# Softmax denominators of eight heads summed from GpSimd's key-tile sums, behind the second transfer of values

## The chip, the core and the metric

One core of a Trainium2 chip runs the whole program. The metric is the device time of one execution in microseconds (us). The engines are TensorE (PE in the profile, PEld its weight loads), VectorE (DVE), ScalarE (ACT), GpSimd (POOL) and the DMA queues, here almost all issued by SyncE (SP). Each engine executes its own instructions in order and waits for others on semaphores.

## What is computed

The reference is a block of three residual layers over 8 sequences of 256 positions and 128 channels: a mixture-of-experts attention, a delta-rule layer, and the same attention again. All inputs are fp32. The attention is what the change touches:

```python
x = x + 0.5 * attention(layernorm(x))       # 16 heads of 64, 8 experts, 2 chosen
x = x + delta_rule(layernorm(x))
x = x + 0.5 * attention(layernorm(x))

# attention, per sequence b and head h
q = x @ Wq[h].T ; k = x @ Wk[h].T
v = sum over the 2 chosen experts e of sigmoid(gate) * (x @ Wv[e].T)
probs = softmax(q @ k.T / 8)                # over 256 keys
attn = probs @ v
res = sum over the 2 chosen output experts e of attn @ Wo[e].T
```

A softmax needs, for every head and query, the sum of the exponentials over the 256 keys: the denominator.

## The kernel before

Each sequence goes through the attention in stages named norm, front (projections, gates, mixed values), attend (scores, exponentials, weighted values, denominators) and output (choice of output experts). The stages are pipelined over the sequences: one round holds the attend stage of one sequence, the front of the next and the output of the one before. `ATTEND_STEPS` is a list written by hand that fixes the order of all steps of a round, and each engine walks that list and issues its own part of each step. There are 16 rounds with an attend stage, 8 in each of the two attention layers. Twelve of them hold all three stages (called full rounds here). The first round of each layer has no output stage; the last of the first layer is interleaved with the delta-rule layer, and the last of the second (the closing round) has its own list, `CLOSING_STEPS`, and no front.

The steps that matter, in the order of a round:

- `("scores", c)`, c = 0 to 7: TensorE fills two PSUM banks with transposed scores of heads 2c and 2c+1 (two key tiles of 128 keys each), and ScalarE writes their exponentials to `PT` in SBUF. `PT` has eight slots, one for each head, two key tiles in each; heads 8 to 15 take the slots of heads 0 to 7 again.
- `"blocks"`: four GpSimd multiplications build `bdo` from `maskP`, which a DMA brings from `maskT` of the end of the round before.
- `("top", 0)` to `("top", 3)`: VectorE chooses two experts, in twelve instructions that each read 512 elements a partition; four read one tile and eight read two tiles of SBUF. The first nine (L895 to L905) run about beside the first and second `values`.
- `("values", g)`, g = 0 to 3, done by `attended(g)`: TensorE multiplies `PT` of four heads with `v` (32 instructions in the profile, bank 6), and then with `ones` (16 instructions, bank 7), which leaves the sums over keys of those heads in the bank named `den`. Every fp32 matmul stands as two instructions in the profile. ScalarE then reads bank 6 (`attn_out`), and only then may the next `("values", g)` write it.
- `"omix0"`: TensorE multiplies `bdo` with `aT`. `"pv1"`: one projection to expert values. `("qk", c)`: projections to queries and keys.

Half of TensorE's steps split the array in parts: `values` and the sums run in four parts of 32 columns (128*32 in the profile), `omix` in two of 64 (128*64), scores in two of 64 rows (64*128), projections over the whole array (128*128).

The functions that the change touches, and what calls them:

## Time and profile before

| | us |
|---|---|
| median of 3 runs | 1034.28 |
| lowest and highest | 1033.04, 1037.69 |
| profiled execution | 1038.52 |
| span of its instructions | 1036.8 |

The mean granted clock of TensorE in the profiled execution is 0.945 of full speed. The profiled execution took 4.2 us more than the median; 1.7 us of its time lie around the span. The rows of the profile that the prediction reads stand further below, in numbered groups.

### The profile page before, as it was taken

How to read it: one execution, taken by the hardware profiler on the slowest of the kernel's cores; microseconds unless marked ns; L12 is line 12 of the kernel's file. 1: busy time of each engine (PE TensorE's matmuls, PEld its weight loads, DVE VectorE, ACT ScalarE, POOL GpSimd, SP SyncE). 2: the span in 40 equal slices, each digit the busy share in tenths (PEclk: the TensorE clock that was granted, in tenths of full speed). 3: DMA queues.
4: the chain of work that ended last, by engine and by line, in shares of the span. 5: the costliest groups of instructions: out<-in, count | busy, mean ns of one | idle time of the engine just before them, and what ended most of it. 6: DMA issues, size and time to landing. Idle time of an engine off the chain costs nothing.

```text
span 1036.8 us, 37954 instructions
## 1 busy us (share of the span) xinstructions
PE 949.0 (92%) x16714; PEld 748.8 (72%) x16714; DVE 723.2 (70%) x1443; ACT 523.9 (51%) x1104; POOL 212.4 (20%) x243
## 2 busy tenths in 40 slices
PE   5699999999999886999999989789999999999993
PEld 3577878778777665777777777667777787787872
DVE  4778888978787744566656556467878778788723
ACT  3156665666656553333333333145656656666561
POOL 7302121321213213012222100011222212222121
PEclk9599999999999998999999989579999999999995
DMA  5000101101011000000000001001001011010101
GB/s 132 7 17 13 22 9 22 26 9 22 10 21 25 8 2 7 3 3 3 3 3 3 3 3 22 1 2 22 20 16 22 8 22 23 13 23 8 22 8 46
DMA packets 46273, 17.00 MB, mean 16 GB/s; under 512 B 36768, under 2 KB 46112, under 8 KB 46112
## 3 DMA queue, kind: packets, MB, share of 16 engines
q1 hardware_dynamic: 45296, 14.19, 7.0%
q8 instruction: 134, 2.20, 0.9%
q10 hardware_dynamic: 816, 0.39, 0.2%
q14 instruction: 27, 0.22, 0.1%
HBM read 3.04 MB, written 1.05 MB: 4 GB/s over the span
## 4 chain that ended last, share of the span: by engine, by line
PE 80%; DVE 11%; ACT 4%; issue 3%; DMA 1%; POOL 1%; SPq 0%; ACTq 0%; DVEq 0%
PE bank L1279 11%; PE bank L1259 9%; PE bank L1447 9%; PE bank L1329 7%; PE bank L1286 5%; PE bank L1248 4%; PE bank L1239 4%; PE bank L1352 3%; PE bank L1360 3%; PE bank L1232 3%; PE bank L1240 2%; PE bank L1241 2%; PE bank L1261 2%; DVE negm L929 2%; PE bank L1227 2%
## 5 line engine op out<-in xcount | busy, mean ns | idle before, releaser
L929 DVE TENSOR_REDUCE negm<-bank 128x2 f32<-128x512 f32 x256 | 164.4, 684 | 36.1 <-PE bank L1248 32.7
L1050 ACT ACTIVATE PT<-bank 128x512 f32<-128x512 f32 x256 | 137.7, 612 | 52.7 <-PE bank L1261 51.9
L699 POOL TENSOR_TENSOR bdo<-maskP,own 128x512 f32<-128x512 f32 x62 | 87.7, 1446 | 287.9 <-DMA maskP<-maskT 287.9
L923 DVE TENSOR_TENSOR qkl<-bank,qkh 128x512 fp32r<-128x512 f32 x128 | 86.4, 684 | 61.3 <-ACT qkh L1063 61.3
L1279 PE MATMUL bank<-PT,v 128*32 128x256 f32 x2048 | 128.0, 390 | 0.7 <-ACT attn L1058 0.7
L1063 ACT ACTIVATE qkh<-bank 128x512 fp32r<-128x512 f32 x128 | 75.4, 601 | 80.8 <-PE bank L1241 79.0
L1279 PEld LDWEIGHTS bank<-PT,v 128*32 128x32 f32 x2048 | 91.6, 166 | 30.6 <-issue 14.3
L1058 ACT ACTIVATE attn<-bank 128x256 f32<-128x256 f32 x128 | 70.8, 660 | 70.9 <-PE bank L1279 70.9
L692 POOL TENSOR_TENSOR bdv<-mixT,own_pair 128x256 f32<-128x256 f32 x64 | 46.8, 766 | 240.1 <-DVE mixT L918 240.0
L1239 PE MATMUL bank<-xTh,Wh 128*128 128x256 f32 x256 | 90.8, 355 | 3.7 <-DVE qkl L923 3.3
L1329 PE MATMUL bank<-pvT,bdv 32*32 32x64 f32 x4096 | 76.5, 225 | 3.5 <-issue 3.3
L1329 PEld LDWEIGHTS bank<-pvT,bdv 32*32 32x32 f32 x4096 | 65.8, 111 | 13.9 <-issue 8.1
L1240 PE MATMUL bank<-xTl,Wh 128*128 128x256 f32 x256 | 75.1, 293 | 0.0
L1241 PE MATMUL bank<-xTh,Wl 128*128 128x256 f32 x256 | 75.0, 293 | 0.0
L1259 PE MATMUL bank<-qkh 64*128 64x256 f32 x512 | 62.9, 320 | 10.8 <-ACT PT L1050 8.1
L1248 PE MATMUL bank<-qkh 64*128 64x256 f32 x512 | 64.5, 323 | 8.9 <-DVE negm L929 8.8
L1286 PE MATMUL bank<-PT,ones 128*32 128x256 f32 x1024 | 68.7, 384 | 1.7 <-ACT PT L1050 1.7
L1087 ACT ACTIVATE vm<-bank 128x512 f32<-128x512 f32 x64 | 38.2, 597 | 62.2 <-PE bank L1329 62.2
L1117 ACT ACTIVATE yT<-bank 64x256 f32<-64x256 f32 x128 | 51.5, 402 | 32.5 <-PE bank L1352 31.4
L1248 PEld LDWEIGHTS bank<-qkh 64*128 64x128 f32 x512 | 48.6, 198 | 25.8 <-issue 21.1
L1239 PEld LDWEIGHTS bank<-xTh,Wh 128*128 128x128 f32 x256 | 50.8, 199 | 20.2 <-issue 5.4
L1259 PEld LDWEIGHTS bank<-qkh 64*128 64x128 f32 x512 | 41.7, 185 | 29.6 <-issue 16.0
(214 smaller groups left out, 1881.2 us busy)
## 6 DMA issues: line engine op xcount, KB each, us to landing
pvT<-pv SPq DMA_DIRECT2D x256, 32.0 KB
maskP<-maskT SPq DMA_DIRECT2D x64, 32.0 KB, 1.8
x<-L_attn_hidden_states SPq DMA_DIRECT2D x1, 896.0 KB, 8.7
out<-x SPq DMA_DIRECT2D x1, 896.0 KB, 4.8
bdv<-L_ffn_Wq SPq DMA_DIRECT2D x1, 512.0 KB, 5.2
bdv<-L_ffn_Wk SPq DMA_DIRECT2D x1, 512.0 KB, 7.5
bdv<-L_ffn_Wv ACTq DMA_DIRECT2D x1, 256.0 KB, 5.9
bdv<-L_ffn_Wo SPq DMA_DIRECT2D x1, 256.0 KB, 8.0
```

Source lines behind the costliest of these rows:

```text
L699: pool.tensor_tensor(bdo[:, j:j + 8, :, :], maskP[:, :, j:j + 8].rearrange("p e l -> p l e").unsqueeze(2).to_broadcast([P, 8, 8, E]), own4 ...
L929: dve.tensor_reduce(negm[:, :, DH * (h % 2) + h // 2], bank[b][:, :].rearrange("p (n j) -> p n j", n=NT), X, ALU.max, negate=True).then_in ...
L1050: act.activation(PT[:, slot + a, :, :], read(f"ST{c}{a}")[:, :].rearrange("p (t i) -> p t i", t=NT), ACT.Exp, scale=DH ** -0.5).then_inc(f ...
L1239: pe.matmul(oa, Wh[:, h, :], xTh[:, :], start=True, stop=False)
L1240: pe.matmul(oa, Wh[:, h, :], xTl[:, :], start=False, stop=False)
L1241: last = pe.matmul(oa, Wl[:, h, :], xTh[:, :], start=False, stop=True)
L1248: last = [pe.matmul(o[a][:, L * t:L * t + L], qkh[heads(a), c, 0, P * t:P * t + P], qkh[heads(a), c, 1, :], start=True, stop=True) for a i ...
L1259: pe.matmul(o[a][:, L * t:L * t + L], keys[heads(a), c, 1, P * t:P * t + P], queries[heads(a), c, 0, :], start=keys is qkh and queries is ...
L1279: last = pe.matmul(o[32 * j:32 * j + 32, L * half:L * half + L], v[:, 32 * half:32 * half + 32, H * tj + h], PT[:, h % 8, tj, :], start=(t ...
L1286: last = pe.matmul(sums[32 * j:32 * j + 32, 0:L], ones[:, g, :], PT[:, (GH * g + j) % 8, tj, :], start=(g == 0 and tj == 0), stop=(g == NG ...
L1329: last = pe.matmul(o[r, DH * k:DH * k + DH], mix_rows[r, 8 * j + k, :, :].rearrange("p m h -> p (m h)"), pvT[r, 8 * j + k, :], start=True, ...
L1447: last = pe.matmul(o[r, CH * h:CH * h + CH], left, right, start=True, stop=True)
```

## The change

For heads 0 to 7 GpSimd adds the two key tiles of `PT` into a new tile `PS` (four additions a round, each of 512 elements a partition: two heads, 256 queries). TensorE no longer multiplies `ones` with `PT` inside `("values", 0)` and `("values", 1)`. In their place stands one step `"ones"` behind `"pv1"`, which multiplies `ones` with `PS` for both groups of heads: half of the matmuls that the two groups took before. Groups 2 and 3 stay as they were. The new waits are these: GpSimd's additions wait for the exponentials they read and for TensorE's reading of `PS` in the round before; TensorE's step `"ones"` waits for all four additions; ScalarE's exponentials of heads 8 to 15 wait for the addition that read their slot.

```diff
 ATTEND_STEPS = [("scores", 0), "v", ("scores", 1), "mT1", "blocks", "xT", ("scores", 2), "low", "aT", ("scores", 3), "gate", "pv0",
-                ("values", 0), ("top", 0), "omix0", ("top", 1), ("values", 1), "pv1", "pvT", ("top", 2), ("qk", 0), ("qk", 1),
+                ("values", 0), "add0", ("top", 0), "add1", "omix0", ("top", 1), ("values", 1), "pv1", "ones", "pvT", ("top", 2), ("qk", 0), ("qk", 1),
...
-CLOSING_STEPS = [("scores", 0), "v", ("scores", 1), "mT1", "blocks", ("scores", 2), "aT", ("scores", 3), ("values", 0), ("scores", 4),
-                 "omix0", ("scores", 5), ("values", 1), ("scores", 6), "omix1", ("scores", 7), ("values", 2), "res", ("values", 3),
+CLOSING_STEPS = [("scores", 0), "v", ("scores", 1), "mT1", "blocks", ("scores", 2), "aT", ("scores", 3), ("values", 0), "add0", "add1", ("scores", 4),
+                 "omix0", ("scores", 5), ("values", 1), "ones", ("scores", 6), "omix1", ("scores", 7), ("values", 2), "res", ("values", 3),
...
+        PS = sb("PS", [P, 8, L])
...
+                        elif attend is not None and what in ("add0", "add1"):
+                                g, nth = int(what[3]), attend + phase * B
+                                if nth:
+                                    pool.wait_ge(sums_read, nth)
+                                for c in (2 * g, 2 * g + 1):
+                                    for a in range(2):
+                                        moved(pool, jobs, f"ST{c}{a}", i)
+                                    pool.tensor_tensor(PS[:, 2 * c:2 * c + 2, :], PT[:, 2 * c:2 * c + 2, 0, :], PT[:, 2 * c:2 * c + 2, 1, :],
+                                                      ALU.add).then_inc(sums_ready, 1)
...
                     def probabilities(c):
                         if c >= 4:
                             filled(act, jobs, f"at{c // 2 - 2}", i)
+                            act.wait_ge(sums_ready, 4 * (attend + phase * B) + (c - 3))
...
                         if g == NG - 1:
                             denominators()
                             values()
+                        elif g == 2:
+                            values()
+                            denominators()
                         else:
                             values()
-                            denominators()
+
+                    def first_denominators(n):
+
+                        pe.wait_ge(sums_ready, 4 * n + 4)
+                        o = out_of("den")
+                        for g in range(2):
+                            for j in range(GH):
+                                last = pe.matmul(o[32 * j:32 * j + 32, 0:L], ones[:, g, :], PS[:, GH * g + j, :],
+                                                 start=(g == 0), stop=False, skip_group_check=True)
+                        last.then_inc(sums_read, 1)
...
+                            elif what == "ones":
+                                first_denominators(attend + phase * B)
```

On GpSimd, around the output masks of a full round (L692 is `mix`, L687 `stats`, L699 `blocks`), the kernel before has these instructions:

```order
L692 TENSOR_TENSOR bdv<-mixT,own_pair 128x256 x3
L687 TENSOR_TENSOR rstd<-vare,neg_half 128x2 [waits var_ready]
L699 TENSOR_TENSOR bdo<-maskP,own 128x512 [waits maskP_in]
L699 TENSOR_TENSOR bdo<-maskP,own 128x512 x3
L692 TENSOR_TENSOR bdv<-mixT,own_pair 128x256 [waits mixT_ready]
```

The changed kernel has at the same place (L697, L692 and L713 are the three steps above, L708 the additions):

```order
L697 TENSOR_TENSOR bdv<-mixT,own_pair 128x256 x3
L692 TENSOR_TENSOR rstd<-vare,neg_half 128x2 [waits var_ready]
L713 TENSOR_TENSOR bdo<-maskP,own 128x512 [waits maskP_in]
L713 TENSOR_TENSOR bdo<-maskP,own 128x512 x3
L708 TENSOR_TENSOR PS<-PT 128x512 [waits free5,free4,sums_read]
L708 TENSOR_TENSOR PS<-PT 128x512 [waits free3,free2]
L708 TENSOR_TENSOR PS<-PT 128x512 [waits free5,free4,sums_read]
L708 TENSOR_TENSOR PS<-PT 128x512 [waits free3,free2]
L697 TENSOR_TENSOR bdv<-mixT,own_pair 128x256 [waits mixT_ready]
```

The four additions stand behind the four multiplications of `blocks`, and those wait for a DMA (`maskP_in`).

On TensorE, from the first transfer of values of a full round to the projections, the kernel before has these instructions (L1279 is `values`, L1286 the sums, L1352 `omix0`, L1232 `pv1`, L1239 the first matmul of `("qk", 0)`):

```order
L1279 MATMUL bank<-PT,v 32x256 [waits free2,free7,free3,free6,v_ready]
L1279 MATMUL bank<-PT,v 32x256 x15
L1286 MATMUL bank<-PT,ones 32x256 x8
L1352 MATMUL bank<-bdo,aT 64x64 [waits free0,bdo_ready,aT_ready]
L1352 MATMUL bank<-bdo,aT 64x64 x15
L1279 MATMUL bank<-PT,v 32x256 [waits free3,free2,free6]
L1279 MATMUL bank<-PT,v 32x256 x15
L1286 MATMUL bank<-PT,ones 32x256 x8
L1232 MATMUL bank<-WvT,xT 128x512 [waits free1]
L1239 MATMUL bank<-xTh,Wh 128x256 [waits free0,xlo_ready]
```

The changed kernel has there (L1294 is `values`, L1379 `omix0`, L1247 `pv1`, L1321 the step `"ones"`, L1254 the projection):

```order
L1294 MATMUL bank<-PT,v 32x256 [waits free2,free3,free6,v_ready]
L1294 MATMUL bank<-PT,v 32x256 x15
L1379 MATMUL bank<-bdo,aT 64x64 [waits free0,bdo_ready,aT_ready]
L1379 MATMUL bank<-bdo,aT 64x64 x15
L1294 MATMUL bank<-PT,v 32x256 [waits free3,free2,free6]
L1294 MATMUL bank<-PT,v 32x256 x15
L1247 MATMUL bank<-WvT,xT 128x512 [waits free1]
L1321 MATMUL bank<-PS,ones 32x256 [waits free7,sums_ready]
L1321 MATMUL bank<-PS,ones 32x256 x7
L1254 MATMUL bank<-xTh,Wh 128x256 [waits free0,xlo_ready]
```

Sixteen matmuls of sums have become eight, and they stand between two steps that use the whole array, behind a wait for GpSimd.

## Rows read from the trace of the kernel before

**Rows 1.** The page: busy time of the engines, and the chain that ended last.
```profile
PE 949.0 (92%) x16714; PEld 748.8 (72%) x16714; DVE 723.2 (70%) x1443; ACT 523.9 (51%) x1104; POOL 212.4 (20%) x243
...
PE 80%; DVE 11%; ACT 4%; issue 3%; DMA 1%; POOL 1%; SPq 0%; ACTq 0%; DVEq 0%
```

**Rows 2.** Groups by line and form: busy us, mean ns of one | idle before.
```profile
L699 POOL TENSOR_TENSOR bdo<-maskP,own 128x512 f32<-128x512 f32 x62 | 87.7, 1446 | 287.9 <-DMA maskP<-maskT 287.9
...
L658 POOL TENSOR_TENSOR self_f<-ident,self_f 64x320 f32<-64x320 f32 x2 | 1.9, 934 | 0.2
```

**Rows 3.** Timeline of a full round (second layer): start us, duration us.
```profile
732.38 5.57 POOL L699 TENSOR_TENSOR bdo<-maskP,own 128x512 f32<-128x512 f32 x4 [17.55 <-DMA maskP<-maskT]
...
735.66 1.99 PE L1279 MATMUL bank<-PT,v 128*32 128x256 f32 x32
...
736.93 1.56 DVE L896 TENSOR_TENSOR gdif<-gate,gmax 128x512 f32<-128x512 f32 x1
...
737.77 1.10 ACT L1058 ACTIVATE attn<-bank 128x256 f32<-128x256 f32 x2 [1.30 <-PE bank L1279]
738.45 1.15 PE L1352 MATMUL bank<-bdo,aT 128*64 128x64 f32 x32
...
739.53 1.99 PE L1279 MATMUL bank<-PT,v 128*32 128x256 f32 x32
...
741.32 1.06 PE L1286 MATMUL bank<-PT,ones 128*32 128x256 f32 x16
...
742.31 1.12 PE L1232 MATMUL bank<-WvT,xT 128*128 128x512 f32 x2
742.87 0.69 DVE L905 SCALAR_TENSOR_TENSOR gsel<-gdif,tie 128x512 f32<-128x512 f32 x1
742.87 0.68 PE L1239 MATMUL bank<-xTh,Wh 128*128 128x256 f32 x1
...
744.12 0.39 PE L1239 MATMUL bank<-xTh,Wh 128*128 128x256 f32 x1
...
745.03 0.51 PE L1259 MATMUL bank<-qkh 64*128 64x256 f32 x4
```

**Rows 4.** Timeline, another full round: last instruction of `blocks` and VectorE beside it.
```profile
188.57 1.61 DVE L896 TENSOR_TENSOR gdif<-gate,gmax 128x512 f32<-128x512 f32 x1
...
189.57 1.84 POOL L699 TENSOR_TENSOR bdo<-maskP,own 128x512 f32<-128x512 f32 x1
...
190.21 1.76 DVE L897 SCALAR_TENSOR_TENSOR gsel<-gdif,tie 128x512 f32<-128x512 f32 x1
```

**Rows 5.** Timelines: `blocks` and first values, first and last of twelve full rounds.
```profile
99.37 5.60 POOL L699 TENSOR_TENSOR bdo<-maskP,own 128x512 f32<-128x512 f32 x4 [17.77 <-DMA maskP<-maskT]
...
946.57 5.64 POOL L699 TENSOR_TENSOR bdo<-maskP,own 128x512 f32<-128x512 f32 x4 [19.08 <-DMA maskP<-maskT]
...
102.44 1.99 PE L1279 MATMUL bank<-PT,v 128*32 128x256 f32 x32
...
949.19 1.99 PE L1279 MATMUL bank<-PT,v 128*32 128x256 f32 x32
```

**Rows 6.** Windows (busy us and count by engine, PEclk) and TensorE's timeline behind gaps.
```profile
376.60:380.00 3.40, 3.40 (x26) 2.11 (x30) 2.42 (x13) 0.98 (x2) 0.70 (x1) 0.50 0.02 5
...
376.50 1.50 PE L1509 MATMUL bank<-ident,odd_h 128*128 128x128 f32 x6 [2.13 <-DVE odd_h L801]
377.93 2.95 PE L1279 MATMUL bank<-PT,v 128*32 128x256 f32 x32
...
390.94 1.94 PE L1286 MATMUL bank<-PT,ones 128*32 128x256 f32 x16 [1.74 <-ACT PT L1050]
```

**Rows 7.** Timeline of the closing round.
```profile
989.68 5.45 POOL L699 TENSOR_TENSOR bdo<-maskP,own 128x512 f32<-128x512 f32 x4 [20.83 <-DMA maskP<-maskT]
...
994.32 1.08 ACT L1050 ACTIVATE PT<-bank 128x512 f32<-128x512 f32 x2 [0.84 <-PE bank L1261]
...
995.55 0.50 PE L1259 MATMUL bank<-qkh 64*128 64x256 f32 x4 [0.24 <-ACT PT L1050]
```

More of the change, by code:

```diff
@@ L54 @@
 NG, GH = 4, 4
-STAGE_OF = {"denT": "attend", "weights": "attend", "blocks": "output", "aT": "output", "res": "output", "mT1": "attend", "v": "attend", "stats": "norm", "normalize": "norm"}
+STAGE_OF = {"denT": "attend", "weights": "attend", "blocks": "output", "aT": "output", "res": "output", "mT1": "attend", "v": "attend", "add0": "attend", "add1": "attend", "ones": "attend", "stats": "norm", "normalize": "norm"}
 STAGE_OF.update({f"omix{j}": "output" for j in range(2)})
 ATTEND_STEPS = [("scores", 0), "v", ("scores", 1), "mT1", "blocks", "xT", ("scores", 2), "low", "aT", ("scores", 3), "gate", "pv0",
-                ("values", 0), ("top", 0), "omix0", ("top", 1), ("values", 1), "pv1", "pvT", ("top", 2), ("qk", 0), ("qk", 1),
+                ("values", 0), "add0", ("top", 0), "add1", "omix0", ("top", 1), ("values", 1), "pv1", "ones", "pvT", ("top", 2), ("qk", 0), ("qk", 1),
                 ("scores", 4), ("shift", 0), ("top", 3), "omix1", ("scores", 5), ("shift", 1), "mix", ("qk", 2), ("qk", 3),
@@ L79 @@
     elif name == "values":
-        FFN_BANKS[what] = [(f"at{c}", 6)] + ([("den", 7)] if c == 0 else [])
+        FFN_BANKS[what] = [(f"at{c}", 6)]
+    elif name == "ones":
+        FFN_BANKS[what] = [("den", 7)]
 def ffn_jobs(stages, order):
@@ L378, in build @@
         den_ready = sem("den_ready")
+        sums_ready = sem("sums_ready")
+        sums_read = sem("sums_read")
         bdo_ready = sem("bdo_ready")
@@ L1269, in attended @@
                         o = out_of(f"at{g}")
-                        sums = out_of("den") if g == 0 else bank[jobs.bank("den")]
+                        sums = bank[jobs.bank("den")]
                         for t in range(NT):
@@ L1286, in denominators @@
                                     last = pe.matmul(sums[32 * j:32 * j + 32, 0:L], ones[:, g, :], PT[:, (GH * g + j) % 8, tj, :],
-                                                     start=(g == 0 and tj == 0), stop=(g == NG - 1 and tj == NT - 1), skip_group_check=True)
+                                                     start=False, stop=(g == NG - 1 and tj == NT - 1), skip_group_check=True)
                             if g == NG - 1:
```

## The prediction

> **What bounds the kernel now.** The page comes first. TensorE is busy for 92% of the span and carries 80% of the chain that ended last; GpSimd is busy for 20% and carries 1% [rows 1]. So TensorE's order sets the time, and GpSimd looks free. A share over the whole span does not say when GpSimd is free, so the timeline of one full round comes next [rows 3]. Call the start of the first transfer of values zero (735.66). TensorE then runs values until 1.99, the sums of group 0, `omix0` (2.79 to 3.94), values of group 1 from 3.87, the sums of group 1 (5.66 to 6.72), `pv1` from 6.65, the first projection from 7.21 and the second from 8.46. There is hardly a gap in it. GpSimd's four multiplications of `blocks` run from -3.28 to 2.29, right where the additions would be wanted. All twelve full rounds look so: `blocks` ends 2.53 behind the first values in the first of them and 3.02 in the last [rows 5], 2.7 in the mean of the twelve.
>
> **What the change saves on TensorE.** The sums take four runs of 16 instructions in each of 16 rounds, 1.06 us a run [rows 3]. One run a round goes: 16 x 1.06 = 17 us at most. Two things eat that.
>
> First, behind the first values: with the sums gone `omix0` can start at 1.93 instead of 2.79, and would end at about 3.1. The second values then write the bank that ScalarE reads from 2.11 to 3.21 [rows 3], so they start at 3.27 and not at 3.87 - 0.86 = 3.01. Gain 0.60.
>
> Second, behind the second values: these end at 3.27 + 1.99 = 5.26. A step with another split of the array starts only as the one before it ends: `pv1` at 742.31 behind sums that end at 742.38 [rows 3]. A step of the same split does not wait: the first projection starts at 742.87, 0.56 before `pv1` ends. So `pv1` starts at 5.2 and ends at 6.3. The step `"ones"` now stands between `pv1` and the projection, which are alike, and parts them: it can start at 6.3 only, takes 1.06, and the projection follows at 7.3, against 7.21 before. Without `pv1` under it the first projection takes as long as the second, 745.03 - 744.12 = 0.91 [rows 3], so the second starts at 8.2 against 8.46. If the additions were never late, a full round would gain 0.25 us and no more.
>
> **When the additions end.** GpSimd issues them behind `blocks`, so the first starts at 2.7. The trace has no addition of this form. The nearest row is `blocks` itself, the same 512 elements a partition with two inputs: 1446 ns in the mean [rows 2], 5.45 for four with little beside them in the closing round [rows 7], so 1.37 each. From below, a 320-element operation takes 934 ns [rows 2]; from above, the longest instruction of `blocks` that I show takes 1.84 [rows 4]. I take 1.37 for an addition that nothing disturbs.
>
> It will be disturbed. The first nine instructions of VectorE's choice of experts run just then, and six of them read two tiles of SBUF. Such an instruction takes 0.69 alone and 1.56 beside the last multiplication of `blocks` [rows 3]: it ends 0.55 after GpSimd's instruction does (738.49 against 737.95), so it waited for it. GpSimd waits in its turn: where one of VectorE's instructions ran until 190.18, GpSimd's of 189.57 took 1.84, and VectorE's next one ended at 191.97, again 0.56 after GpSimd's (191.41) [rows 4]. They alternate. VectorE has six such instructions between 1.3 and 7.9 [rows 3], so each of the four additions has one before it: 4 x 1.84, less 0.1 for overlapping starts, is 7.25 us. The additions end at 2.7 + 7.25 = 9.95.
>
> The GPSIMD Engine Reference of the Trainium skill (section "Elementwise — side-by-side cycle accounting") measures 4497 ns for a two-input operation of 2048 fp32 elements, so I estimate 1.12 us for 512, and its "Engine selection" sends elementwise additions to VectorE. By that price and without alternation the additions would end at 7.2, and a full round would lose 0.65 us. The multiplications here, at 1.37 to 1.45, are dearer than that.
>
> **The stall.** TensorE is ready for `"ones"` at 6.3 and gets it at 9.95: 3.65 us of waiting. Queued behind it are the projections, and behind those everything else of the round, since TensorE is in order. The second projection starts at 9.95 + 0.99 + 0.91 = 11.85 against 8.46: 3.4 us a round. Nothing gives it back: TensorE's later steps were not waiting for others, and `maskP` of the next round is made from the end of this one, so `blocks` moves along with the delay. Twelve full rounds: 41 us.
>
> Two waits that I cost at nothing. ScalarE's exponentials of heads 8 to 15 stand behind the projections that wait for all four additions. VectorE's choice of experts, delayed by some 3 us from 743.56 [rows 3], ends near 10.9, while its next piece needs the first projection, which now ends at 11.85; the stall is its cover.
>
> **The clock.** TensorE stood still for 2.13 us ahead of 376.50, and in the stretch behind, 376.60 to 380.00, the granted clock was 0.50 [rows 6], which is 1.2 of 2.4 GHz: 32 matmuls of values took 2.95 there instead of 1.99, and behind another gap, of 1.74, a run of 16 sums took 1.94 instead of 1.06 [rows 3, 6]. A stall of 3.65 in the middle of busy stretches should bring the same in nearly each round. By those two rows it costs 0.9 to 1.0 for the step shown, and something for the next; I take 1.2 a stall. With the closing round that is 13 x 1.2 = 16 us.
>
> **The other rounds.** In the closing round `blocks` ends at 995.13 [rows 7] and VectorE is idle, so the first addition ends at 996.5. The exponentials of scores 4 wait for it, not from 994.32 on as before, and take 1.08; scores 5 need their banks and start at 997.7 instead of 995.55: 2.2 us. The last addition ends at 995.13 + 5.5 = 1000.6, about when the second values do, so nothing more is lost. The first round of each layer has no `blocks`: the additions are early, the second values wait for ScalarE as in the full round, and `"ones"` between `pv1` and the projection costs about 0.4 each, 1 us for both. The last round of the first layer starts `blocks` early and has other work behind the values; I count it as nothing.
>
> **Sum.** 41 + 16 + 2 + 1 = 60 us on the profiled execution's 1038.5: 1098.5. That execution lies 4.2 above the median, so against the median of the runs it is 1034.3 + 60 = **1094 us**. A difference below 0.5% (5.2 us) is about what a measurement of this kernel cannot tell from no change.
>
> **Rivals.**
> - *The stall without one of its two surcharges.* With additions at 1.37 and no alternation they end at 8.1; a round loses 1.55, twelve lose 19, with the other rounds 22: 1056 with the clock at full, 1072 with the clock's 16. With alternation and the clock at full: 1078. For it: alternation shows in two rows, and the clock fell behind gaps among other gaps. Against it: VectorE's six instructions stand just there, and the gap is longer than the ones shown. Chance 0.27.
> - *No stall.* The additions end before 6.3 if they take 0.9 each, the price of the 320-element row. Then 12 x 0.25 and about 1 us in the closing round are gained and 1 lost: 1031, no change that can be told. Against it: every GpSimd row of 512 elements is at least 1.35. Chance 0.07.
> - *Faster.* The 17 us come in full, 1017, if the additions are in time and the new place of `"ones"` costs nothing, that is if steps of different splits overlap. From 0.9 us an addition on this decides. For it: TensorE carries the chain [rows 1]. Against it: no such pair overlaps in the rows. Chance 0.04.
> - *More.* VectorE becomes late as well: if its choice of experts ends behind 11.85 instead of 10.9, the low parts and the maxima move with it, and each further of its instructions beside GpSimd costs 1.56 - 0.69 = 0.9; additions of 1.5 undisturbed make 4 x 0.13 = 0.5 more. Both together are 12 x 1.4 = 17, so 1111. Chance 0.10.
>
> **How the numbers follow.** The forecast has 0.52, with its own range 1080 to 1108. Slower are the forecast, the first rival and the last: 0.89. The range goes from the low end of the first rival, 1056, to the last, 1111; it leaves out no stall, faster and part of the last.
>
> **What would show it.** GpSimd's additions right behind `blocks`, about 1.8 each and about 1.4 in the closing round; VectorE's two-input instructions at 1.5 to 1.8 in all of the choice of experts' first half; TensorE idle for 3 to 4 us before `"ones"` twelve times, put down to the additions; a granted clock of 0.50 behind it; a full round of 42.7 + 3.4 + 1.2 = 47.3 us, where five of them took 949.19 - 735.66, so 42.7 each [rows 3, 5]. The prediction is wrong if an addition takes under 0.9, if `blocks` comes earlier in the changed kernel, or if TensorE does other work in the place of the wait.

## The result and the profile after

The changed kernel takes 1093.66 us in the median of four runs (1091.98 to 1094.8), the kernel before 1034.59 beside it (four runs, 1033.04 to 1037.69). The ratio is 1.0566, 95% interval 1.0548 to 1.0583: 59 us slower. The profiled execution took 1093.1, with a span of 1091.4 and a mean granted clock of 0.929.

The page of the changed kernel, against [rows 1, 2]; groups show busy us, mean ns of one | idle before.

```profile
PE 953.3 (87%) x16458; PEld 746.3 (68%) x16458; DVE 756.9 (69%) x1443; ACT 521.5 (48%) x1104; POOL 313.9 (29%) x307
...
PE 63%; POOL 15%; DVE 9%; ACT 8%; issue 4%; DMA 0%; SPq 0%; ACTq 0%; DVEq 0%; POOLq 0%
...
L713 POOL TENSOR_TENSOR bdo<-maskP,own 128x512 f32<-128x512 f32 x62 | 87.7, 1447 | 285.0 <-DMA maskP<-maskT 285.0
...
L708 POOL TENSOR_TENSOR PS<-PT 128x512 f32<-128x512 f32 x64 | 102.0, 1620 | 28.0 <-ACT PT L1065 28.0
```

TensorE runs 256 instructions fewer and is busy 4 us more, because part of its work ran at the lower clock. GpSimd is busy for only 29%, but now carries 15% of the chain that ended last, against 1%. The multiplications of `blocks` are unchanged at 1.45 us; the additions take 1.62 in the mean.

The timeline of the full round that answers to [rows 3] (start us, duration us). `blocks` is L713, the additions L708, the choice of experts L909 to L919, the step `"ones"` L1321.

```profile
755.99 5.57 POOL L713 TENSOR_TENSOR bdo<-maskP,own 128x512 f32<-128x512 f32 x4 [17.53 <-DMA maskP<-maskT]
...
759.27 1.99 PE L1294 MATMUL bank<-PT,v 128*32 128x256 f32 x32
...
760.54 1.56 DVE L910 TENSOR_TENSOR gdif<-gate,gmax 128x512 f32<-128x512 f32 x1
...
761.51 6.80 POOL L708 TENSOR_TENSOR PS<-PT 128x512 f32<-128x512 f32 x4
762.14 1.68 DVE L911 SCALAR_TENSOR_TENSOR gsel<-gdif,tie 128x512 f32<-128x512 f32 x1
...
763.86 0.69 DVE L913 TENSOR_REDUCE grank<-gsel 128x64 f32<-128x512 f32 x1
...
764.47 1.13 PE L1247 MATMUL bank<-WvT,xT 128*128 128x512 f32 x2
764.58 0.94 DVE L914 TENSOR_TENSOR gsel<-gsel,grank 128x512 f32<-128x512 f32 x1
...
765.56 1.63 DVE L915 SCALAR_TENSOR_TENSOR gdif<-gsel,gdif 128x512 f32<-128x512 f32 x1
...
767.95 0.92 DVE L918 TENSOR_TENSOR gdif<-gdif,gmax 128x512 f32<-128x512 f32 x1
...
768.37 1.73 PE L1321 MATMUL bank<-PS,ones 128*32 128x256 f32 x16 [2.77 <-POOL PS L708]
...
768.89 0.69 DVE L919 SCALAR_TENSOR_TENSOR gsel<-gdif,tie 128x512 f32<-128x512 f32 x1
...
770.40 0.42 PE L1255 MATMUL bank<-xTl,Wh 128*128 128x256 f32 x1
...
772.41 0.69 DVE L937 TENSOR_TENSOR qkl<-bank,qkh 128x512 fp32r<-128x512 f32 x1 [2.83 <-ACT qkh L1078]
...
772.54 0.50 PE L1274 MATMUL bank<-qkh 64*128 64x256 f32 x4
```

Counted from the first values (759.27), `blocks` ends at 2.29, the additions at 9.04, `pv1` at 6.33, and TensorE takes up `"ones"` at 9.10, after 2.77 us in which it had nothing to do. The sums then take 1.73 instead of 1.06, and pieces of the projection 0.42, where a run at full clock has 0.28 (738.24, with `"ones"` alone, below). Over the twelve full rounds `blocks` ends 2.27 to 3.95 behind the first values, the additions 9.02 to 10.68, and the gap is 2.75 to 4.42, 3.36 in the mean. The view of waits puts all of it down to the additions (us in total, times, longest):

```profile
PE bank L1321 <- POOL PS L708: 40.3, 12, 4.4
```

Windows behind three of the twelve gaps (columns as in [rows 6]; PEclk is the first number behind the brackets).

```profile
207.05:212.00 4.95, 4.95 (x78) 4.06 (x78) 3.38 (x6) 2.22 (x4) 0.00 (x0) 1.00 0.31 50
...
768.37:773.50 5.13, 5.13 (x42) 3.89 (x44) 2.10 (x4) 1.20 (x2) 0.00 (x0) 0.67 0.31 50
...
909.46:914.50 5.04, 5.04 (x30) 3.54 (x32) 1.19 (x2) 0.81 (x2) 0.00 (x0) 0.50 0.34 48
```

Nine of the twelve gaps were followed by a stretch at 0.50, which is 1.2 of 2.4 GHz, four of them by two in a row (in the third window the clock is 0.50 throughout). Behind the other three, of 2.76, 3.30 and 3.22 us, it stayed at 1.00. In the same five us TensorE gets through 78 instructions at full clock, 42 with one such stretch and 30 with two.

The closing round, against [rows 7].

```profile
1040.82 5.40 POOL L713 TENSOR_TENSOR bdo<-maskP,own 128x512 f32<-128x512 f32 x4 [20.12 <-DMA maskP<-maskT]
...
1046.18 4.96 POOL L708 TENSOR_TENSOR PS<-PT 128x512 f32<-128x512 f32 x4
1047.52 1.08 ACT L1065 ACTIVATE PT<-bank 128x512 f32<-128x512 f32 x2 [2.63 <-POOL PS L708]
1048.76 0.79 PE L1274 MATMUL bank<-qkh 64*128 64x256 f32 x4 [2.91 <-ACT PT L1065]
...
1050.76 2.51 PE L1294 MATMUL bank<-PT,v 128*32 128x256 f32 x32
```

Here nothing of VectorE's stands beside the additions, and four take 4.96, so 1.26 to 1.28 each. ScalarE's exponentials of scores 4 wait 2.63 for the first of them, TensorE's scores 5 wait 2.91 for ScalarE, and the clock falls behind that wait too (0.79 for 0.50).

Against the profiled execution before, the span is 54.6 longer: the twelve full rounds take 54.2 more (4.5 each in the mean, from 2.35 to 8.03), the closing round 3.25 and the two first rounds 0.06 and 0.02; the last round of the first layer takes 2.3 less, and the time ahead of the first values 0.5 less.

### The profile page after: what moved, and what is told of

It is laid out like the page before. It is cut to its first block, busy times and chain, and to the rows that moved or that the text cites. A ratio compares the mean times of both kernels' runs of the same rounds, so it can differ in the third digit from the quotient of the medians.

```text
span 1091.4 us, 37586 instructions
## 1 busy us (share of the span) xinstructions
PE 953.3 (87%) x16458; PEld 746.3 (68%) x16458; DVE 756.9 (69%) x1443; ACT 521.5 (48%) x1104; POOL 313.9 (29%) x307
## 4 chain that ended last, share of the span: by engine, by line
PE 63%; POOL 15%; DVE 9%; ACT 8%; issue 4%; DMA 0%; SPq 0%; ACTq 0%; DVEq 0%; POOLq 0%
PE bank L1476 9%; PE bank L1274 8%; POOL PS L708 8%; PE bank L1356 7%; PE bank L1294 6%; ACT PT L1065 5%; POOL bdo L713 4%; PE bank L1263 4%; PE bank L1254 4%; PE bank L1387 3%; PE bank L1301 3%; PE bank L1255 3%; PE bank L1256 3%; PE bank L1321 2%; PE bank L1379 2%
## 5 line engine op out<-in xcount | busy, mean ns | idle before, releaser
L713 POOL TENSOR_TENSOR bdo<-maskP,own 128x512 f32<-128x512 f32 x62 | 87.7, 1447 | 285.0 <-DMA maskP<-maskT 285.0
L1294 PE MATMUL bank<-PT,v 128*32 128x256 f32 x2048 | 128.1, 391 | 4.8 <-ACT attn L1073 4.8
L1294 PEld LDWEIGHTS bank<-PT,v 128*32 128x32 f32 x2048 | 91.5, 166 | 35.6 <-issue 14.4
L708 POOL TENSOR_TENSOR PS<-PT 128x512 f32<-128x512 f32 x64 | 102.0, 1620 | 28.0 <-ACT PT L1065 28.0
L697 POOL TENSOR_TENSOR bdv<-mixT,own_pair 128x256 f32<-128x256 f32 x64 | 46.9, 764 | 171.6 <-DVE mixT L932 171.4
L1254 PE MATMUL bank<-xTh,Wh 128*128 128x256 f32 x256 | 88.9, 347 | 3.7 <-DVE qkl L937 3.5
L1274 PE MATMUL bank<-qkh 64*128 64x256 f32 x512 | 65.6, 332 | 14.9 <-ACT PT L1065 11.9
L1255 PE MATMUL bank<-xTl,Wh 128*128 128x256 f32 x256 | 78.3, 306 | 0.0
L1256 PE MATMUL bank<-xTh,Wl 128*128 128x256 f32 x256 | 78.1, 305 | 0.0
L1263 PE MATMUL bank<-qkh 64*128 64x256 f32 x512 | 64.4, 323 | 12.1 <-DVE negm L943 11.7
L1254 PEld LDWEIGHTS bank<-xTh,Wh 128*128 128x128 f32 x256 | 54.1, 211 | 22.2 <-issue 9.9
L678 POOL TENSOR_TENSOR vm<-vm,neg_half 128x16 f32<-128x16 f32 x8 | 23.2, 2900 | 143.2 <-DVE vm L805 143.2
```

Of the source, the lines that this page charges most:

```text
L708: pool.tensor_tensor(PS[:, 2 * c:2 * c + 2, :], PT[:, 2 * c:2 * c + 2, 0, :], PT[:, 2 * c:2 * c + 2, 1, :], ALU.add).then_inc(sums_ready, 1)
L713: pool.tensor_tensor(bdo[:, j:j + 8, :, :], maskP[:, :, j:j + 8].rearrange("p e l -> p l e").unsqueeze(2).to_broadcast([P, 8, 8, E]), own4 ...
L1254: pe.matmul(oa, Wh[:, h, :], xTh[:, :], start=True, stop=False)
L1255: pe.matmul(oa, Wh[:, h, :], xTl[:, :], start=False, stop=False)
L1256: last = pe.matmul(oa, Wl[:, h, :], xTh[:, :], start=False, stop=True)
L1263: last = [pe.matmul(o[a][:, L * t:L * t + L], qkh[heads(a), c, 0, P * t:P * t + P], qkh[heads(a), c, 1, :], start=True, stop=True) for a i ...
```

## The experiments

The theory after the result: TensorE's order behind the late additions costs the time, in three parts that can be taken apart: the wait itself, the lower clock behind it, and VectorE's lateness, which the wait hides. The rivals: that additions beside VectorE cost the time by themselves, whether or not TensorE waits; that the new place of `"ones"` costs it; and that the clock would have fallen anyway.

In the table, "a round" is the mean of five full rounds of the second layer, from first values to first values, with its difference to the 42.71 of before.

| kernel | median us | ratio (95%) | a round |
|---|---|---|---|
| changed kernel | 1093.66 | 1.0566 (1.0548 to 1.0583) | 47.31, +4.60 |
| `"ones"` alone | 1027.77 | 0.9922 (0.9891 to 0.9952) | 42.19, -0.52 |
| additions alone | 1046.28 | 1.0108 (1.0090 to 1.0127) | 43.24, +0.53 |
| no wait for the sums | 1046.18 | 1.0106 (1.0080 to 1.0132) | 43.40, +0.69 |
| busy during the wait | 1065.42 | 1.0296 (1.0280 to 1.0313) | 45.21, +2.50 |
| `"ones"` late | 1057.28 | 1.0233 (1.0196 to 1.0269) | 44.33, +1.62 |
| half the additions ahead of `blocks` | 1049.50 | 1.0136 (1.0121 to 1.0152) | 43.56, +0.85 |
| additions behind the second projection | 1031.00 | 0.9947 (0.9927 to 0.9967) | 42.65, -0.06 |
| additions behind the first projection | 1043.01 | 1.0083 (1.0063 to 1.0103) | 43.49, +0.78 |
| the same, sums early in one round | 1042.75 | 1.0068 (1.0043 to 1.0093) | 44.01, +1.30 |

The diffs are against the changed kernel, but for the last two, each of which is against the kernel just ahead of it.

### The parts of the change apart

**`"ones"` alone.** GpSimd's additions are left out, and `"ones"` reads a constant tile `fixed` at its new place.

```diff
-                        elif attend is not None and what in ("add0", "add1"):
...
-                            act.wait_ge(sums_ready, 4 * (attend + phase * B) + (c - 3))
...
-                        pe.wait_ge(sums_ready, 4 * n + 4)
...
-  last = pe.matmul(o[32 * j:32 * j + 32, 0:L], ones[:, g, :], PS[:, GH * g + j, :],
+  last = pe.matmul(o[...], ones[:, g, :], fixed[:, :].unsqueeze(1).to_broadcast([P, 4, CH]),
```

> TensorE's part alone: the sums of heads 0 to 7 are one run behind pv1 as in the change, but read a constant tile, and there are no additions (so the denominators of all heads leave out heads 0 to 7 and are replaced by constants). Theory (the new place between two projections costs nearly all that the eight dropped matmuls save): 0.25 us a full round gained, 1031 us, 1028 to 1034. Rival (the dropped matmuls would save all their time): 1017 us.

It came out 7.2 us faster, a hair beyond what was expected. The full round:

```profile
730.19 1.99 PE L1286 MATMUL bank<-PT,v 128*32 128x256 f32 x32
...
736.43 1.07 PE L1312 MATMUL bank<-fixed,ones 128*32 128x256 f32 x16
737.43 0.38 PE L1246 MATMUL bank<-xTh,Wh 128*128 128x256 f32 x1
...
738.24 0.28 PE L1246 MATMUL bank<-xTh,Wh 128*128 128x256 f32 x1
...
739.04 0.51 PE L1266 MATMUL bank<-qkh 64*128 64x256 f32 x4
```

`"ones"` starts at 6.24 behind the first values and the first projection at 7.24, later than before (7.21), although TensorE has run 16 instructions fewer by then: it starts only 0.07 before `"ones"` ends (737.50). The second projection starts at 8.05 (8.46 before), and scores 4 at 8.85 (9.37 before). So the place does cost something, but the round keeps 0.52. That rival falls.

**Additions alone.** The kernel before, plus the additions: `"ones"` goes, and the sums return to their places in `attended(g)`.

```diff
-                ("values", 0), "add0", ("top", 0), "add1", "omix0", ("top", 1), ("values", 1), "pv1", "ones", "pvT", ("top", 2), ("qk", 0), ("qk", 1),
+                ("values", 0), "add0", ("top", 0), "add1", "omix0", ("top", 1), ("values", 1), "pv1", "pvT", ("top", 2), ("qk", 0), ("qk", 1),
...
+                            denominators()
```

> The kernel before with GpSimd's four additions a round put in, and the exponentials' wait for them; nobody reads the sums, and TensorE does all its own sums as before. It measures the additions' price for VectorE without a wait on TensorE. Theory: VectorE's choice of experts ends 10.5 to 11 us behind the first values instead of 7.9, while its next piece is due at 9.2 in the round of before: 0.5 to 1.5 us a full round, and some 2.5 us in the closing round, where the exponentials wait: 1042 to 1055 us. Rival (all of the 59 us is this mutual delay): above 1075 us. Other rival (it costs nothing): 1034 to 1037 us.

1046.28, as expected: 11.3 us from additions whose sums TensorE never reads.

```profile
738.37 6.82 POOL L704 TENSOR_TENSOR PS<-PT 128x512 f32<-128x512 f32 x4
...
746.49 1.29 DVE L933 TENSOR_TENSOR qkl<-bank,qkh 128x512 fp32r<-128x512 f32 x2
...
747.33 1.15 PE L1373 MATMUL bank<-bdo,aT 128*64 128x64 f32 x32 [0.40 <-DVE qkl L933]
```

The additions hold up VectorE, its low parts `qkl` come late, and TensorE waits 0.40 for them at `omix1` (the second step of `omix`). The closing round loses 3.7, because its exponentials wait for the additions.

**No wait for the sums.** The changed kernel with additions and `"ones"` in place, but `"ones"` reads the constant tile.

```diff
-                        pe.wait_ge(sums_ready, 4 * n + 4)
...
-  last = pe.matmul(o[32 * j:32 * j + 32, 0:L], ones[:, g, :], PS[:, GH * g + j, :],
+  last = pe.matmul(o[...], ones[:, g, :], fixed[:, :].unsqueeze(1).to_broadcast([P, 4, CH]),
```

> The changed kernel with everything in its place, additions too, but the step of ones reads a constant tile and so doesn't wait for the additions (the denominators of heads 0 to 7 are replaced by constants). Theory (the wait and the half clock behind it are the loss): without the wait the 59 us shrink to what the additions do to VectorE: -0.25 plus 0.5 to 2 us a full round, 2.5 in the closing round: 1038 to 1058 us, and no gap ahead of the ones. Rival (VectorE's delay is the loss): above 1070 us, with TensorE waiting for VectorE later in the round.

1046.18, inside the range expected. With `"ones"` alone as its base, the additions cost 18.4 us without TensorE waiting for a sum. In the profiled executions the difference is 14.0 in the twelve full rounds, where `omix1` waits, and 4.9 in the closing round, where ScalarE's exponentials wait for the additions.

```profile
738.32 6.84 POOL L710 TENSOR_TENSOR PS<-PT 128x512 f32<-128x512 f32 x4
...
746.47 1.29 DVE L939 TENSOR_TENSOR qkl<-bank,qkh 128x512 fp32r<-128x512 f32 x2
747.31 1.15 PE L1380 MATMUL bank<-bdo,aT 128*64 128x64 f32 x32 [1.32 <-DVE qkl L939]
```

The wait at `omix1` is 1.32 here. In the changed kernel `qkl` waited for ScalarE instead (772.41, above): the stall had covered VectorE.

### The wait and the clock apart

**Busy during the wait.** The changed kernel; in full rounds TensorE multiplies the constant tile twenty times ahead of the wait, into a part of the bank that nobody reads.

```diff
+                        if front is not None and output is not None:
+                            for k in range(20):
+                                r = slice(32 * (k % 4), 32 * (k % 4) + 32)
+                                pe.matmul(o[r, L:2 * L].rearrange("p (n t) -> p n t", n=4), ones[:, 0, :],
+                                          fixed[:, :].unsqueeze(1).to_broadcast([P, 4, CH]), start=True, stop=True, skip_group_check=True)
+                        pe.wait_ge(sums_ready, 4 * n + 4)
```

> The changed kernel with 20 matmuls on a constant tile put in front of the wait for the sums in each full round, into the half of the bank that nobody reads: about 2.4 us of work of no use, less than the shortest wait of the changed kernel (2.75 us). The wait itself stays as long. Theory (each half-clock stretch behind the wait costs about 1.45 us, 13 of them in the twelve full rounds): the clock stays full and 15 to 20 us come back, 1073 to 1080 us. Rival (the clock behind the wait costs nothing, since other engines set the time there): 1092 to 1096 us.

1065.42, below the 1073 to 1080 expected. The clock's part is real, but not all of the 28.7 us is its; the part on the prediction takes them apart. The same round, and the window behind its gap:

```profile
745.84 1.99 PE L1296 MATMUL bank<-PT,v 128*32 128x256 f32 x32
...
748.15 6.81 POOL L710 TENSOR_TENSOR PS<-PT 128x512 f32<-128x512 f32 x4
...
752.08 2.37 PE L1323 MATMUL bank<-fixed,ones 128*32 128x256 f32 x40
...
755.01 1.07 PE L1328 MATMUL bank<-PS,ones 128*32 128x256 f32 x16 [0.56 <-POOL PS L710]
...
757.62 0.51 PE L1276 MATMUL bank<-qkh 64*128 64x256 f32 x4
```

```profile
755.01:760.00 4.99, 4.99 (x78) 4.09 (x78) 3.41 (x6) 2.25 (x4) 0.00 (x0) 1.00 0.31 50
```

`"ones"` starts at 9.17 as before (9.10), so in this round the additions were no earlier and the wait is as long. But the clock is 1.00, and scores 4 start at 11.78 behind the first values instead of 13.27. None of the twelve rounds has a half-clock stretch. More work on TensorE made the kernel 28 us faster.

### Other places for the work

**`"ones"` late.** `"ones"` moves to just ahead of the third values.

```diff
-                ... ("values", 1), "pv1", "ones", "pvT", ("top", 2), ("qk", 0), ("qk", 1),
+                ... ("values", 1), "pv1", "pvT", ("top", 2), ("qk", 0), ("qk", 1),
...
-                ("values", 2), "stats", "res", ("qk", 4), ...
+                "ones", ("values", 2), "stats", "res", ("qk", 4), ...
```

> The step of ones moves from behind pv1 to just ahead of the third transfer of values, which runs in the same split of the array; GpSimd's additions stay where they are. Theory (TensorE waits for additions that end about 9.5 us behind the first values): the third transfer starts some 13 us behind the first, so the wait is gone, and with it the half clock behind it. TensorE gains 0.6 + 1.0 - 0.9 = 0.7 us a full round; against it stands VectorE's choice of experts, which the additions delay by about 3 us and which has lost its cover: 0 to 2 us a round. 1026 to 1050 us. Rival (the loss is VectorE and GpSimd holding each other up, and the wait only shows it): most of the loss stays, above 1065 us.

It missed: 1057.28, above the range. No sum is waited for any more, but the cover is gone.

```profile
753.30 1.15 PE L1379 MATMUL bank<-bdo,aT 128*64 128x64 f32 x32 [1.88 <-DVE qkl L937]
```

```profile
PE bank L1379 <- DVE qkl L937: 26.4, 12, 2.5
```

Twelve waits at `omix1`, 26.4 us (total, times, longest), come from VectorE's lateness, and they are longer than the 1.32 above because TensorE now reaches `omix1` sooner. Nor is the half clock gone: behind three of the twelve, of 2.43, 2.50 and 1.89 us, the granted clock fell. The stretch behind the shortest of the three:

```profile
247.20:250.50 3.30, 3.30 (x46) 3.18 (x43) 3.23 (x6) 1.60 (x4) 0.00 (x0) 0.50 0.34 47
```

**Half the additions ahead of `blocks`.** `"add0"` moves ahead of `"blocks"`, where GpSimd waits for the mask's DMA anyway.

```diff
-... "mT1", "blocks", "xT", ...  ("values", 0), "add0", ("top", 0), "add1", "omix0", ...
+... "mT1", "add0", "blocks", "xT", ...  ("values", 0), ("top", 0), "add1", "omix0", ...
```

> The changed kernel with the first two of the four additions ahead of blocks on GpSimd, the other two behind it as before. Theory (the wait is the sum of what GpSimd has to do behind the arrival of the masks): the two additions run before the masks land, blocks starts some 1.3 us later, and the additions end 7 us behind the first values instead of 9.4; the wait ahead of the ones falls from 3.4 to about 1 us, too short for the half clock: 12 x (2.4 + 1.4) = 45 us less than the changed kernel, 1045 to 1060 us. Rival (the wait comes from something else than GpSimd's place, or the later blocks make omix wait instead): 1080 us or more.

1049.50, as expected. Two additions cost 2.72 there, but they push `blocks` back; the last two take 3.40 and TensorE waits 1.11.

```profile
733.84 2.72 POOL L708 TENSOR_TENSOR PS<-PT 128x512 f32<-128x512 f32 x2 [16.11 <-ACT PT L1065]
...
736.51 6.05 POOL L713 TENSOR_TENSOR bdo<-maskP,own 128x512 f32<-128x512 f32 x4
...
742.52 3.40 POOL L708 TENSOR_TENSOR PS<-PT 128x512 f32<-128x512 f32 x2
...
745.98 1.07 PE L1321 MATMUL bank<-PS,ones 128*32 128x256 f32 x16 [1.11 <-POOL PS L708]
```

No full round has a half-clock stretch behind this wait.

**Additions behind the second projection.** In full rounds the additions wait for TensorE's second projection, by which time VectorE's first nine instructions are almost done; `"ones"` stands between the third values and their sums. In the closing round `"add0"` stands ahead of `blocks`.

```diff
+                                if "qk1" in jobs.at and front is not None and output is not None:
+                                    filled(pool, jobs, "qk1", i)
...
                         elif g == 2:
                             values()
+                            first_denominators(attend + phase * B)
                             denominators()
```

> A version that follows from the causes: in full rounds GpSimd starts its additions only when TensorE has ended the second projection, where VectorE's first nine instructions of the choice of experts are over, and TensorE takes the sums inside the third transfer of values, which has the same split; in the closing round the first two additions stand ahead of blocks. Theory: neither the wait nor VectorE's delay is left; two runs of 16 go (0.6 and 1.0 us) and one comes (0.9): 0.7 us a full round, and about 4 us in the other rounds: 1020 to 1028 us, faster than the kernel before. Rival (VectorE is late wherever the additions stand, or they end too late for the exponentials): 1035 us or more.

1031.00: 4 us faster than the kernel before (interval 0.9927 to 0.9967), and short of what was expected.

```profile
824.93 5.71 POOL L708 TENSOR_TENSOR PS<-PT 128x512 f32<-128x512 f32 x4 [4.52 <-PE bank L1256]
...
826.55 1.08 ACT L1065 ACTIVATE PT<-bank 128x512 f32<-128x512 f32 x2 [1.07 <-POOL PS L708]
...
827.78 0.50 PE L1274 MATMUL bank<-qkh 64*128 64x256 f32 x4 [0.44 <-ACT PT L1065]
```

The exponentials of scores 4 now wait 1.07 for the first addition, and TensorE 0.44 for them. TensorE waits so in eight of the twelve full rounds, 0.34 to 0.44. The two of the five rounds in the table that are free of it are 0.37 and 0.39 shorter than before, so most of what a round gains is given back there.

**Additions behind the first projection.** To take that wait away, the additions start one us sooner.

```diff
-                                if "qk1" in jobs.at and front is not None and output is not None:
-                                    filled(pool, jobs, "qk1", i)
+                                if "qk0" in jobs.at and front is not None and output is not None:
+                                    filled(pool, jobs, "qk0", i)
```

> As the version with late additions, but they start behind the first projection instead of the second, about 1 us earlier. There the exponentials of scores 4 waited 1.07 us for the first addition, and TensorE then up to 0.44 us for them. Theory: that wait goes, against a part of an addition beside VectorE's ninth instruction: 0.2 to 0.5 us a full round less, 1024 to 1029 us where the version before had 1031. Rival (the last of VectorE's nine instructions is delayed and the projections' low parts with it): 1031 to 1037 us.

1043.01, which is 9 us above its before, where the kernel it was to better is 4 below, and above the rival's 1031 to 1037 too; the rival's mechanism held.

```profile
833.95 5.98 POOL L708 TENSOR_TENSOR PS<-PT 128x512 f32<-128x512 f32 x4 [3.49 <-PE bank L1256]
...
834.67 1.66 DVE L919 SCALAR_TENSOR_TENSOR gsel<-gdif,tie 128x512 f32<-128x512 f32 x1
...
837.20 1.15 PE L1380 MATMUL bank<-bdo,aT 128*64 128x64 f32 x32 [1.00 <-DVE qkl L937]
```

Another full round of the same execution:

```profile
792.58 1.80 PE L1380 MATMUL bank<-bdo,aT 128*64 128x64 f32 x32 [2.15 <-DVE qkl L937]
```

One us sooner is enough for an addition to stand beside the ninth of VectorE's instructions: 1.66 instead of 0.69, `qkl` late by as much, and `omix1` waits 1.00. In three of the twelve full rounds the eighth instruction is held up as well (1.73 at 788.29), and `omix1` waits 2.15. Behind two of these three waits the clock fell, and those two rounds are 3.0 and 3.1 longer than before: most of the 7.5 us by which the twelve are longer.

**The same, with the sums early in the last round of the first layer**, where that kernel had lost 1.06.

```diff
+                        early = phase == 0 and front is None
...
+                            if not early:
+                                first_denominators(attend + phase * B)
...
+                            if g == 1 and early:
+                                first_denominators(attend + phase * B)
```

> The same, and in the last round of the first layer, where GpSimd is done long before, the ones follow the second transfer of values at once, in the same split, as no projection stands there. In the changed kernel that round gained 2.3 us over the kernel before, in the version with late additions it lost 0.3. Theory: those 2 to 3 us come back: 1021 to 1027 us. Rival (it was the chance of the clock in that round): as the run beside it.

1042.75, as the run beside it, and the round still loses 0.70. The place of the sums is not what that round depends on; what is stays open.

## Why the prediction came out where it did

By medians, the 59.1 us split into four steps between kernels: -7.2 for `"ones"` alone, +18.4 when the additions run but TensorE does not wait for their sums, +19.2 when TensorE waits at full clock (which replaces much of VectorE's lateness in the full rounds by the stall), and +28.7 between the busy kernel and the changed one (1093.66 against 1065.42, each to its own before), most of it the clock.

**The cause and its place held.** The additions stand behind `blocks`, `blocks` behind a DMA; GpSimd and VectorE alternate; TensorE stands still twelve times ahead of `"ones"`; the clock falls behind most of the gaps; VectorE's lateness is hidden by the stall.

**The shift of the second projection was too large: 3.4 us predicted, 2.5 measured.** The run that keeps TensorE busy shows it without the clock: 2.50 a round, so 30 us in twelve instead of 41. (In the changed kernel `"ones"` starts 0.39 later in the mean of the twelve, 9.67 against 9.28, so the stall costs some 33 there.) In the round shown, `"ones"` started at 9.17 rather than 9.95. Two terms were mis-sized. An addition beside VectorE takes 1.70 to 1.77, not 1.84; the 1.84 was the longest instruction that I had shown. `blocks` ended 2.3 behind the first values in four of those five rounds rather than at the mean of 2.7. The rest, 0.1, is the pace of the projections: 0.81 from the first to the second when the step ahead shares no split with them (738.24 - 737.43, with `"ones"` alone), not the 0.91 that I took over from the second.

**The same pace made the saving too small: 0.25 predicted, 0.52 measured** with `"ones"` alone. Each of the two projections is 0.1 shorter there (the second takes 739.04 - 738.24 = 0.80 against 0.91), and the first starts at 7.24 rather than 7.3. This also leaves little of the 0.4 that I had for each first round: 0.06 and 0.02 were measured.

**The clock: the price of a stall was too small and the number of stalls too large.** I had 1.2 for each of thirteen, 16 us. Counted from `"ones"`, scores 4 start 2.61 or 2.62 later in every full round of the busy run, and 2.61 later in the three rounds of the changed kernel where the clock stayed up (755.01 to 757.62 above). Behind one stretch at half clock it is 3.51 to 4.17 (768.37 to 772.54), behind two in a row 4.66 to 4.73. In the round shown, scores 4 and the whole round come 1.49 later than in the busy run; that is the price of one stretch. What I left out is that a stretch can be followed by another, as it was behind four gaps: there the round lost 2.2 to 4.2 against the busy run, of which 2.1 to 2.7 remain when the later `"ones"` of those rounds is taken off. Nine gaps with a stretch make some 17 us by these prices.

The 28.7 between the two kernels is more than that. In the profiled executions, 28.2 us apart, the twelve full rounds make 25.8. Of these, 4.7 are `"ones"` starting earlier in the busy run, as `blocks` ended 2.44 behind the first values in the mean there and 2.88 in the changed kernel; why is open. Some 4 more stand in one round, the last full one of the first layer, where the changed kernel's clock was 0.50 a second time, long behind the gap:

```profile
379.60:388.00 8.40, 7.20 (x46) 5.21 (x46) 8.32 (x8) 2.72 (x6) 8.40 (x8) 0.50 0.01 2
```

The busy run has no such stretch in that round. The page TensorE: Matmul & The Clock Gate of the Trainium skill (section "HAM oscillation — how this bites in real kernels") takes half of the time at the lower clock as its price. By the mean clocks, 0.929 over 1091.4 and 0.953 over 1063.2, the changed kernel spends about 55 us more at half clock than the busy one, so I estimate 27.5 by the page's rule, and the trace agrees in the total, 28.2; as 4.7 of the total are the earlier `"ones"`, that closeness is partly chance. At the 0.933 to 0.936 of the changed kernel's other runs the rule would give 20 to 23.

**The round of 47.3 us that I had forecast and the 47.3 measured agree because two errors cancel.** In those five rounds the stall came to about 2.9 (2.5, and 0.4 for the later `"ones"`) instead of 3.4, and the clock to about 1.7 instead of 1.2. The sum itself does not agree: it was made against the profiled execution before, for which it gave 60 us where 54.6 were found. I then took off 4.2 for that execution's distance to the median; the changed kernel's profiled execution lies at its own median, and by medians the difference is 59. That 1094 lies so near 1093.66 is owed to these errors too, and so in part to luck.

**The addition undisturbed was too dear: 1.37 predicted from `blocks`, 1.26 to 1.28 measured in the closing round.** The estimate of 1.12 from the Trainium skill (GPSIMD Engine Reference, "Elementwise — side-by-side cycle accounting") is below both. In the closing round, its place in the sum, scores 5 start 7.13 behind the first values, against 5.31 before (995.55 - 990.24): 1.8 later, not 2.2. The round is 3.25 longer in all; the rest is probably the lower clock behind that wait.

**Alternation held with a correction.** I had all six two-input instructions of VectorE at 1.5 to 1.8. In the round shown three were (L910, L911, L915); L914 and L918 took 0.94 and 0.92, as they follow a reduction that ran at its usual 0.69 while the addition under way went on; the sixth, L919, came after the last addition and took 0.69 (in three of the twelve rounds it met that addition and took 1.63). Every addition was held up all the same.

**The last round of the first layer came out 2.3 shorter, where I had nothing.** With `"ones"` alone it is 3.6 shorter, so it is not due to the additions. But there the full round ahead of it is 1.8 longer, in the changed kernel 8.0, which is the highest of the twelve; the stretch holds the delta-rule layer as well, and the execution before lies 4.2 above its median. Whether the change gains there is open.

**The rivals.** The stall with alternation and without the clock, which I put at 1078, is what the busy run makes, at 1065. VectorE becoming late did not hold TensorE up while the stall stood. It did in the kernels without the stall whose additions still stood beside VectorE's first nine instructions; behind the second projection, `omix1` did not wait for it.

## What to carry to other kernels

Ask of an engine that looks idle not how busy it is but when it is free in the round, what it stands behind, and which engine's instructions it will run beside: here 64 additions on an engine that was 80% idle cost 18 us in a kernel whose TensorE never waited for their sums. A stall of an engine that is in order hides other engines' lateness, so a stall removed is worth less than it measures: moving `"ones"` away uncovered 26 us of waits for VectorE. Behind a stall of TensorE count the lower clock as a term of its own, at what the trace shows for one stretch, allow for a second one, and do not expect it behind every stall.

## What the runs showed of the hardware

GpSimd's additions delay only some of VectorE's instructions. Those that read two tiles of SBUF went from 0.69 to between 0.92 and 1.75 in the full rounds of the changed kernel; the reductions beside the same additions stayed at 0.69. The GPSIMD Engine Reference of the Trainium skill (section "Key points") names just this contention, with instructions of two SBUF inputs, and the trace agrees.

Gaps of nearly the same length had no fixed effect on the clock: behind 2.76 us (at 207.05) it stayed at 1.00, behind 2.77 (at 768.37) it fell. With `"ones"` late it fell behind a wait of 1.89 (at 246.97) and stayed up behind one of 2.49 in another round. Filling 2.37 of such a wait with useless matmuls left no half-clock stretch behind any of the twelve, and the kernel was 28 us faster, some 17 of them by the clock behind these waits.
